# Half tiles of the experts: the low part of the third weight matrix written by VectorE instead of GpSimd

## The diff under test

GpSimd's `w3_part` and the `w3` flag go. VectorE's `w_part(*after, 2)` is done in the half tiles too, after `h_lo` of the third group. It counts up the same semaphore, `w3_lo_ready`. GpSimd's `take_meta` then follows `add` directly. Nothing else changes.

```diff
@@ GpSimd
-            def w3_part(i, p):
-                n = 2 * i + p
-                hold(pool, passed, w_hi_ready, 3 * n + 3)
-                cols = slice(2 * PART, 3 * PART)
-                g.tensor_tensor(w_lo[p][:, cols], w_raw[p][:, cols], w_hi[p][:, cols].bitcast(F32), ALU.subtract)\
-                    .then_inc(w3_lo_ready, 1)
-
...
-            def tile(i, p, part, w_before=T, w3=False, w_after=T):
+            def tile(i, p, part, w_before=T, w_after=T):
 
                 before, after = ((i - 1, 1), (i, 1)) if p == 0 else ((i, 0), (i + 1, 0))
                 add(*before, w_before, added_by(2 * i + p - 1, part))
-                if w3:
-                    w3_part(*after)
                 if w_after:
                     take_meta(*after, w_after)
...
@@ VectorE, tile()
                     if w == HALF and hc == 0 and not final:
                         for k in range(2):
                             w_part(*after, k)
+                    if w == HALF and hc == 2 and not final:
+                        w_part(*after, 2)
                     if hc == 0 and not final:
                         x_part(*after, w_after)
```

More of the change, by code:

```diff
@@ L1330, in _ @@
             tile(SINGLE // 2 - 1, 1, 0, w_after=HALF)
-            tile(SINGLE // 2, 0, 0, T, True, HALF)
+            tile(SINGLE // 2, 0, 0, T, HALF)
             with pool.Fori(SINGLE // 2, LAST - 1) as i:
-                tile(i, 1, 1, HALF, True, HALF)
-                tile(i + 1, 0, 1, HALF, True, HALF)
-            tile(LAST - 1, 1, 1, HALF, True, HALF)
+                tile(i, 1, 1, HALF, HALF)
+                tile(i + 1, 0, 1, HALF, HALF)
+            tile(LAST - 1, 1, 1, HALF, HALF)
             tile(LAST, 0, 1, HALF, w_after=None)
```

## The computation

```python
def _L0_ffn_ref(x, sw1, sw2, sw3, ew1, ew2, ew3, rw, rb):
    shared = jnp.einsum('bth,hd->btd', jax.nn.silu(jnp.einsum('btd,dh->bth', x, sw1)) * jnp.einsum('btd,dh->bth', x, sw2), sw3)
    probs = jax.nn.softmax(jnp.einsum('btd,de->bte', x, rw) + rb, axis=-1)
    w, idx = jax.lax.top_k(probs, TOP_K)
    ...
    h = jax.nn.silu(jnp.einsum('btd,edh->beth', x, ew1)) * jnp.einsum('btd,edh->beth', x, ew2)
    eout = jnp.einsum('beth,ehd->betd', h, ew3)
    routed = jnp.einsum('betd,bte->btd', eout, gates)
    return shared + routed
x = x + _L0_xattn_ref(ctx_2048, _layernorm(x, axis=-1), L0_xattn_b, itok_Bx1_68_817)
x = x + _L0_ffn_ref(_layernorm(x, axis=-1), ...)
```

## The kernel as it stood

| | before |
|---|---|
| median of 3 runs | 1738.68 us |
| profiled execution | 1738.21 us |
| its span | 1736.0 us |
| mean granted TensorE clock | 0.965 |
| TensorE matmul busy | 1585.1 us (91%) |
| VectorE busy | 1262.4 us (73%) |
| ScalarE busy | 973.9 us (56%) |
| GpSimd busy | 929.9 us (54%) |
| third low part, by GpSimd in half tiles | 14 times, starts 1542.9 to 1709.4 us |

### Profiler output for the unedited kernel

The page is one execution under the profiler, slowest core; times in us unless marked ns, Lnnn a source line. Parts: engine busy times, 40 slices in busy tenths (PEclk is TensorE's granted clock), DMA queues, the critical chain, the costliest instruction groups (busy, mean ns, idle before and its releaser), DMA issues. The chain is left out here.

```text
span 1736.0 us, 40722 instructions
## 1 busy us (share of the span) xinstructions
PE 1585.1 (91%) x12580; PEld 1321.8 (76%) x12580; DVE 1262.4 (73%) x2911; ACT 973.9 (56%) x1814; POOL 929.9 (54%) x1352
## 2 busy tenths in 40 slices
PE   5999999999999999999999479999999999988886
PEld 3677777777777777777776368888989898888776
DVE  6888888888888888888887465656565555567764
ACT  3765555555555555555556145656555555555553
POOL 6455676666667666666764354444443434354444
PEclk9999999999999999999999689999999999999888
DMA  6323233232323324233323466666666666666662
GB/s 211 113 74 112 98 113 101 90 128 79 122 96 110 102 89 130 79 122 96 110 92 117 139 184 163 139 161 142 160 139 161 140 160 137 143 159 163 171 163 26
DMA packets 164489, 218.56 MB, mean 126 GB/s; under 512 B 12492, under 2 KB 123596, under 8 KB 164428
## 3 DMA queue, kind: packets, MB, share of 16 engines
q1 hardware_dynamic: 136684, 181.20, 32.5%
q0 software_dynamic: 27744, 36.59, 13.0%
HBM read 141.09 MB, written 76.66 MB: 125 GB/s over the span
## 5 line engine op out<-in xcount | busy, mean ns | idle before, releaser
L1311 POOL DMA_INDIRECT out_rows<-y_out,idx x150 | 236.1, 1574 | 405.1 <-ACT y_out L1444 356.4
L659 DVE TENSOR_REDUCE negm<-s_ps 128x2 f32<-128x512 f32 x512 | 328.3, 682 | 22.8 <-PE s_ps L910 20.1
L846 ACT ACTIVATE prob<-st_ps 128x512 f32<-128x512 f32 x512 | 279.9, 603 | 38.8 <-PE st_ps L922 32.4
L1389 PE MATMUL y<-w_hi,h_hi 128*128 128x256 f32 x600 | 175.4, 292 | 13.2 <-DVE h_lo L1520 13.2
L1520 DVE TENSOR_TENSOR h_lo<-h_full,h_hi 128x512 fp32r<-128x512 f32 (+1 forms) x180 | 148.0, 822 | 53.2 <-ACT h_hi L1459 53.2
L858 ACT CAST k_rows<-tp 128x512 fp32r<-128x512 f32 x128 | 75.4, 589 | 190.6 <-PE tp L896 190.6
L1389 PE MATMUL y<-w_lo,h_hi 128*128 128x256 f32 x600 | 174.0, 290 | 0.0
L1389 PE MATMUL y<-w_hi,h_lo 128*128 128x256 f32 x600 | 173.7, 290 | 0.0
L1453 ACT ACTIVATE act_g<-gate 128x512 f32<-128x512 f32 (+1 forms) x180 | 94.9, 527 | 130.5 <-PE up L1369 130.2
L951 PE MATMUL ff<-fx_hi,w_hi 128*128 128x256 f32 x448 | 139.8, 312 | 28.2 <-DVE fh L683 28.1
L1508 DVE TENSOR_TENSOR w_lo<-w_raw,w_hi 128x1024 fp32r<-128x1024 f32 x118 | 143.3, 1224 | 29.4 <-ACT w_hi L1433 29.4
(11 more groups left out here) (212 smaller groups left out, 4469.9 us busy)
## 6 DMA issues: line engine op xcount, KB each, us to landing
w_raw<-in_L_ffn_ew SPq DMA_DIRECT2D x129, 512.0 KB, 4.8
slot_rows<-zeros SPq DMA_DIRECT2D x43, 516.0 KB, 9.5
stages<-xn_rows SPq DMA_DIRECT2D x64, 258.0 KB, 5.1
c_in<-in_ctx SPq DMA_DIRECT2D x32, 512.0 KB, 4.3
rows<-slot_rows SPq DMA_DIRECT2D x28, 516.0 KB, 4.3
xn_rows<-xn SPq DMA_DIRECT2D x32, 258.0 KB, 2.7
x_in<-in_x SPq DMA_DIRECT2D x32, 256.0 KB, 4.5
x_res<-in_x SPq DMA_DIRECT2D x32, 256.0 KB, 2.8
```

Of the source, the lines that this page charges most:

```text
L659: v.tensor_reduce(negm[:, j, mine], s_ps[:, a * HALF:(a + 1) * HALF].rearrange("p (h s) -> p h s", h=2), AX.X, ALU.max, negate=True).then_ ...
L846: a.activation(prob[:, s % 4, cols], st_ps[:, cols], ACT.Exp).then_inc(exp_done, 1)
L1311: g.indirect_dma_start(out, bass.IndirectOffsetOnAxis(ap=idx[p][:, c:c + 1], axis=0), y_out[p][:, c, :], None, compute_op=ALU.add).then_in ...
L1389: last = t.matmul(y[:, k, c * D:(c + 1) * D], a[:, hc, tok:tok + P], b[:, at:at + D], start=(m == 0), stop=(m == 3 * HC - 1))
```

## A guess before measuring

No engine was taken as full; TensorE's stall for VectorE's late `h_full` set the pace. Stall of 2.4 to 2.9 us less about 0.8, plus 0.5 of clock: about 2.3 us for 13 to 14 tiles, 31 us, giving 1708 us (1698 to 1722).

## Timing with the edit

The changed kernel takes 1691.6 us (median of 4 runs, 1690.02 to 1694.49), the kernel before 1738.36 us in the same comparison. The two profiled executions, from which all rows here are read, took 1738.21 and 1694.49 us (the second is the highest of its four), so their spans, 1736.0 and 1692.4 us, differ by 43.6 us.

The account below looks back on a forecast made before the run.

Parts of the forecast that it names:

- The forecast that VectorE can take the write over cheaply: Half tiles: VectorE's added 1.222 us write, behind the third group's `h_lo`, brings TensorE a wait of about 0.8 us.
- The stall: Half tiles: TensorE's wait for `h_full`, late behind `h_lo` during GpSimd's write, goes: 2.4 to 2.9 us per tile.
- The clock: TensorE in half tiles: with the long stall gone, 0.5 of 1.4 us per tile comes back from the granted clock.
- The other side: Half tiles: 1.222 us more VectorE chain per tile, old stall returns as waits for weights; about 1745 us; slower 0.03.
- The transfers: Half tiles: a tile's transfers must rise from 160 to about 195 GB/s; bursts leave room, but less slack.

## Afterwards

### Why the prediction was right in direction and too small in size

**The main cause.** While GpSimd subtracted in SBUF (2.9 us per half tile), VectorE's next instruction with two SBUF inputs, `h_lo`, stood still: 2.8 to 3.6 us for one of 0.43 us. `h_full`, without which TensorE does not start its next group, came behind it. That idle time and the lower clock with it were what the change took away: TensorE's idle time fell by 26.3 us and its busy time by 15.75 us over 13 half tiles. Replacing GpSimd's subtraction by memsets of at least the same length, semaphores and place unchanged, brought the time to 1690.9 us, and `h_lo` to 0.43 us in the middle of the memset; adding an unused subtraction on GpSimd to the changed kernel brought it to 1751.3 us. So it is neither GpSimd's slowness nor a late low part, but its subtraction against an instruction of VectorE with two SBUF inputs, and what the memset lacks of it above all is the reads. The attention stage of the kernel before agrees: beside a subtraction on GpSimd an addition of two SBUF tiles took 1.42 us on average for 0.68 us alone, and a product with one input in PSUM took its usual 0.42 us. The Trainium skill, page "SBUF — State Buffer", section "Who interferes with whom", says that a VectorE instruction with two SBUF inputs contends with a GpSimd instruction that reads SBUF, and not with one that only writes it, and that the ports which the two engines share are an exclusive lock. These runs agree: `h_lo` took 3.3 us on average against the subtraction and ended 0.3 us after it in all 14 cases, and it took 0.43 us against the memset.

**The forecast that VectorE can take the write over cheaply: right, and too pessimistic.** The prediction counted a new wait of about 0.8 us for `h_lo` of the last group. The changed kernel shows 4.5 us in 13 tiles, 0.35 us each: TensorE has the next tile's first group and most of the first sum of `down` to do meanwhile. These 4.5 us are all of TensorE's idle time there, so the 1.22 us write can cost it 0.35 us per tile at most. With memsets on GpSimd and no third write on VectorE, 13 periods took 126.20 us against 126.45 us; but there the loads were also issued about 2 us later in the tile, and ScalarE waited up to 2.0 us for weights, so the two windows do not price the write.

**The stall: right in mechanism, and close in size partly by luck.** The prediction took 2.4 to 2.9 us per tile less the 0.8 us, which leaves about 1.8 us. TensorE's idle time fell by 26.3 us over 13 periods, 2.03 us each. All of its idle time before was 2.37 us per tile, so the stall was counted too large, and the 0.35 us that stayed were less than the 0.8 us counted: the two misses offset each other in part. The stall had been read from one tile as the one large wait. In 8 of 13 tiles TensorE lost 2.3 to 3.0 us ahead of `gate`; in the other 5 the stall hit the third group and not the second, and the longest wait, ahead of `y`, was of 0.7 to 2.1 us.

**The clock: the step that failed.** The prediction let only 0.5 us of 1.4 us per tile come back, and this term was mis-sized. The granted clock went from 0.89 to 1.00, its upper level of 2.4 GHz, over the whole stretch of half tiles, and TensorE's busy time for the same work from 137.68 to 121.93 us: 1.21 us per tile, 15.75 of the 42.1 us saved. The guess of a third had no row behind it. The profile before could have told more: in windows of 8 us the granted clock was 1.00 from 1604 to 1620 us, where the waits had been under 0.8 us until the last, and 0.79 right behind two waits of 1.27 and 0.61 us. So the waits of this stretch and its lost clock belong together. With idle work put on VectorE, waits of 1.0 us per tile left the clock at 1.00, waits of 2.1 us gave 0.91, waits of 2.7 us 0.88. The length of one wait does not settle it: single waits of 1.3 us per tile (the subtraction in four pieces) and of up to 1.6 us (the memsets) left it at 1.00. But the change left waits of 0.35 us, below all of these, so the whole loss of clock had to be entered.

**The sum.** Forecast: 1.8 us of stall and 0.5 us of clock in 13.5 tiles, 31 us. Measured: 2.03 us and 1.21 us, 3.24 us in 13 periods, 42.1 us; 4.6 us in the last stretch to the end; 3.1 us the other way ahead of the half tiles, where nothing was changed; 43.6 us between the two profiled executions, and 46.8 us between the medians. The clock term alone was 0.7 us per tile too small, 9 us in 13 tiles. With 1.21 us in its place the forecast would have been about 1698 us, at the lower end of its range and still 6 us above the 1691.6 us measured; the rest lies mostly in the smaller waits that stayed, in the last stretch and in the spread of the executions. The period was 12.96 us and not 12.7 us, and became 9.73, not 10.4 us.

**The other side, that the time would grow because VectorE's chain gets longer: did not come.** VectorE is busy 93.1 of 126.5 us in the half tiles after the change. Its lateness does carry over where there is no slack: with one idle subtraction of 1.2 us added ahead of the second group's `h_lo`, a tile took 1.13 us more.

**The transfers, which were expected to keep slack: right.** They moved 204 GB/s in the half tiles, against 153 GB/s before, and no wait for weights shows in that stretch of the changed kernel. With the memsets, where the load was issued about 2 us later in the tile at about the same period, such waits do show (9.4 us in 7 waits), so the slack is small.

### What to carry to other kernels

Count a subtraction or the like on GpSimd as time on VectorE too, if VectorE meets it with an instruction that has two SBUF inputs: moving 2.9 us of GpSimd's work to 1.22 us on VectorE freed VectorE. Look at the duration of single instructions, not at busy shares: one `h_lo` of 3.5 us among others of 0.43 us names the collision at once. And price long waits of TensorE together with the clock that goes with them: here 2.03 us of idle time per tile came with another 1.21 us of slower matmuls.

### What the runs showed of the hardware

- GpSimd's subtraction of 128x1024 stopped VectorE's `h_lo` to its end in all 14 cases of the kernel before, although `h_lo` is recorded as started from 0.4 us ahead of it to 0.4 us behind it. With the subtraction put back one was recorded 0.34 us ahead (1637.87 against 1638.21 us) and lasted 3.56 us. Records of GpSimd are rough, so this order is not proof of who was first.
- VectorE's product of an SBUF tile and a PSUM tile, 128x256, took 0.42 us beside GpSimd's subtraction (12 cases, 5 of them over nearly its whole length) and without it; its sum of two SBUF tiles, 128x512, took 0.68 us alone and 1.42 us on average beside one (13 cases).
- The blocking goes the other way as well, as it seems: GpSimd's copy of `meta`, which now meets VectorE's `w_lo`, takes 1407 ns on average after the change (13 copies), and 923 ns before (12 copies). No run isolates this.
- Four pieces of 128x256 in a row on GpSimd, 3.36 us together and 1.08 us each in the median, held one `h_lo` for 2.47 us: here the cuts did not let the other engine in at each boundary.
- TensorE's granted clock over 13 half tiles was 1.00 with waits of 1.0 us in each, 0.91 with 2.1 us, 0.88 with 2.7 us. It was 1.00 over nine half tiles with one wait of 1.3 us in each, and 0.79 in the 8 us behind waits of 1.27 and 0.61 us in the kernel before.
